# x0's later taps added by accumulating transfers, with a four-class inverse transform and earlier scatters

**Profiler page.** One profiled execution on the slowest core, in us unless ns is written; L12 is line 12 of the kernel. 1 busy time (PEld: TensorE's weight loads), 2 busy tenths in 40 slices (PEclk: granted clock), 3 DMA queues, 4 the chain that ended last, 5 costly groups with the idle time before them and its releaser, 6 DMA issues.

```text
span 583.9 us, 11116 instructions
## 1 busy us (share of the span) xinstructions
PE 526.2 (90%) x3164; PEld 459.3 (79%) x3165; DVE 459.6 (79%) x1063; ACT 372.2 (64%) x769; POOL 373.7 (64%) x337
## 2 busy tenths in 40 slices
PE   4999999999999999999887399999999998988754
PEld 2788887877778778787755399999999997988643
DVE  5869897989989899897889874555555988787853
ACT  4627476837668386584609165777777785876652
POOL 0082324786877878778676877776676776767730
PEclk9899999999999999999796699999999999999777
DMA  7629221562533424322983966666558998989984
GB/s 251 204 65 388 89 73 51 204 195 95 146 109 128 126 82 144 108 91 82 338 275 105 285 219 191 195 203 196 177 189 267 340 308 313 333 287 371 362 288 149
DMA packets 72375, 117.10 MB, mean 201 GB/s; under 512 B 10006, under 2 KB 54103, under 8 KB 72026
## 3 DMA queue, kind: packets, MB, share of 16 engines
q1 hardware_dynamic: 43114, 62.38, 34.3%
q0 software_dynamic: 21136, 45.76, 22.8%
q10 hardware_dynamic: 8080, 8.41, 4.1%
HBM read 72.87 MB, written 47.87 MB: 207 GB/s over the span
## 4 chain that ended last, share of the span: by engine, by line
PE 60%; DVE 20%; DMA 10%; ACT 5%; issue 3%; SPq 1%; POOL 1%; ACTq 0%; POOLq 0%; DVEq 0%
PE bank L796 10%; PE bank L887 9%; PE bank L984 6%; PE bank L986 6%; PE bank L985 6%; PE bank L944 4%; PE bank L828 4%; PE bank L774 4%; PE bank L1034 4%; DMA xt<-expert_rows 3%; DMA token_parts<-ty,goes 2%; DVE slot L1613 2%; PE bank L1007 2%; PE bank L936 2%; DVE stats L1387 2%
## 5 line engine op out<-in xcount | busy, mean ns | idle before, releaser
L743 POOL DMA_INDIRECT token_parts<-ty,goes x144 | 143.2, 994 | 57.7 <-issue 32.8
L715 POOL DMA_INDIRECT expert_rows<-row,slot x112 | 128.2, 1144 | 46.1 <-issue 30.7
L984 PE MATMUL bank<-w_hi,xtT_hi 128*128 x288 | 87.2, 303 | 8.9 <-DVE xtT_lo L1716 8.9
L986 PE MATMUL bank<-w_hi,xtT_lo 128*128 x288 | 81.2, 282 | 0.0
L985 PE MATMUL bank<-w_lo,xtT_hi 128*128 x288 | 80.9, 281 | 0.0
L774 PE MATMUL bank<-zt,mats 128*128 128x256 f32 x256 | 58.4, 383 | 5.1 <-DVE slot L1613 5.1
L984 PEld LDWEIGHTS bank<-w_hi,xtT_hi 128*128 128x128 f32 x288 | 54.6, 190 | 9.2 <-issue 9.1
L1254 ACT ACTIVATE ty<-bank,xt 128x256 f32<-128x256 f32 x144 | 60.4, 472 | 0.1
L887 PE MATMUL bank<-mats,Y 128*128 128x256 f32 x256 | 58.6, 388 | 0.8 <-DVE Y L1473 0.8
L774 PEld LDWEIGHTS bank<-zt,mats 128*128 128x128 f32 x256 | 47.8, 190 | 13.2 <-DVE slot L1613 7.2
L1716 DVE TENSOR_TENSOR xtT_lo<-bank,xtT_hi 128x512 fp32r<-128x512 f32 x72 | 49.3, 686 | 8.8 <-ACT xtT_hi L1243 8.8
(11 more groups left out here) (211 smaller groups left out, 1344.0 us busy)
## 6 DMA issues: line engine op xcount, KB each, us to landing
xt<-expert_rows SPq DMA_DIRECT2D x144, 129.0 KB, 2.6
row<-token_parts SPq DMA_DIRECT2D x21, 640.0 KB, 7.2
row_last<-token_parts SPq DMA_DIRECT2D x7, 640.0 KB, 6.1
xT<-in_xT SPq DMA_DIRECT2D x8, 512.0 KB, 4.1
xtok<-in_x SPq DMA_DIRECT2D x8, 512.0 KB, 3.4
w_hi<-in_w POOLq DMA_DIRECT2D x1, 4096.0 KB, 17.1
w_lo<-in_w SPq DMA_DIRECT2D x4, 1024.0 KB, 10.8
xT_hi<-in_xT POOLq DMA_DIRECT2D x7, 512.0 KB, 4.6
```

The costliest lines, as they stand in the source:

```text
L715: pool.indirect_dma_start(out=rows_d, out_offset=bass.IndirectOffsetOnAxis(ap=slot[q][:, n:n + 1], axis=0), in_=src[:, n // TOPK, n % TOPK ...
L743: pool.indirect_dma_start(out=parts_d, out_offset=bass.IndirectOffsetOnAxis(ap=goes[:, q_ * UNROLL + u:q_ * UNROLL + u + 1].bitcast(U32), ...
L984: te_.matmul(ps, x_hi, w_hi, start=first, stop=False)
L986: return te_.matmul(ps, x_lo, w_hi, start=False, stop=last)
```

**Starting point.**

| | before |
|---|---|
| median of the timed runs | 581.61 us |
| the profiled execution's own time | 585.71 us |
| its span | 583.9 us |
| PE busy | 526.2 us (90%) |
| DVE busy | 459.6 us (79%) |
| ACT busy | 372.2 us (64%) |
| POOL busy | 373.7 us (64%) |
| mean granted TensorE clock | 0.954 |

**Task.**

```python
u = x @ W_in + b_in                       # 256 -> 768
uc = short_conv(u, short_w, short_b)      # three taps: u[t-2]*w0 + u[t-1]*w1 + u[t]*w2 + b
x0, x1, v = split(uc, 3)
v = v * x1
v = causal_fft_conv(v, k, filter_bias)    # k from a small sine network
y = (v * x0) @ W_out + b_out
x = layernorm(x + y)
# mixture of 16 experts, 4 for each token, and a shared expert
w, e = top_k(softmax(x @ gate.T), 4); w /= sum(w)
x = layernorm(x + sum_k w_k * expert_{e_k}(x) + shared(x))
```

**Patch.** Four things are changed together.

- The two later taps of x0 are made by ScalarE into tiles of their own, and two transfers from SBUF to SBUF, issued by GpSimd, add them to x0 with the transfer's accumulate operation. The four GpSimd additions of a batch go.
- The inverse transform folds its frequencies once more: VectorE makes sums and differences of the two halves (four operations for f = 1 in place of two), and TensorE multiplies four classes of 128 output columns with 16 matrix products of 128x128x128, where there were 16 of 128x128x256. The gates and the shared expert's first product now stand ahead of the inverse on TensorE, and the x1 transposes between the fourth and fifth piece of the projection.
- The output bias is added by TensorE (a product with three bf16 rows) and no longer by GpSimd.
- Rows are scattered in groups of 4, 4 and 8 and not 8, 5 and 3, the second group in the same body as the first. VectorE's mean and variance use bn_aggr, its separate cast of the slots is gone, and its loop over the batches is written out.

```diff
-            def add_tap(i, q, c):
-                pool.wait_ge(act_tap, 2 * DC * i + DC + c + 1)
-                nc.gpsimd.tensor_tensor(out=x0[q][:, c, :], in0=x0[q][:, c, :], in1=prodA[:, c, :], op=ALU.add).then_inc(pool_conv, 1)
-            def add_newest(i, q, c):
-                pool.wait_ge(pool_conv, 2 * (DC * i + c) + 1)
-                nc.gpsimd.tensor_tensor(out=x0[q][:, c, :], in0=x0[q][:, c, :], in1=up[VC + c][:, 2:], op=ALU.add).then_inc(pool_conv, 1)
+            def add_taps(i, q):
+                pool.wait_ge(act_tap, 2 * DC * (i + 1))
+                pool.dma_start(x0[q][:, :, :], taps[:, :, :], accum_op=ALU.add).then_inc(x0_sum, 16)
+            def add_newest(i, q):
+                pool.wait_ge(x0_sum, 16 * (2 * i + 1))
+                pool.dma_start(x0[q][:, :, :], ups[:, VC:, 2:], accum_op=ALU.add).then_inc(x0_sum, 16)
...
                 if has_next(i):
-                    add_tap(i + 1, 1 - q, 0)
-                    add_newest(i + 1, 1 - q, 0)
-                    add_tap(i + 1, 1 - q, 1)
-                    pool.wait_ge(ln_var, i + 1)
-                    add_newest(i + 1, 1 - q, 1)
+                    add_taps(i + 1, 1 - q)
...
+                    if has_next(i):
+                        pool.wait_ge(act_row, TT * i - 2)
                     pool.sem_inc(pool_seen, 1)
                     scatters(i - 1, 1 - q, groups_of(i - 1)[0])
+                    if has_next(i):
+                        add_newest(i + 1, 1 - q)
+                        scatters(i - 1, 1 - q, groups_of(i - 1)[1])
...
-                        after(act, pool_conv, 2 * (DC * (i - 1) + n - VC + 1))
+                        after(act, x0_sum, 32 * i)
                     sc.activation(up[n][:, 2:], bank[n % 2][:, :], ACT.Identity, bias=b_in[:, m:m + 1]
...
+                for at, r in enumerate((3, 0, 1, 2)):
+                    if at < 2:
+                        pe_e.wait_ge(dve_Y, YN * (i + 1) - 1 + at)
+                    for c in range(DC):
+                        for part in range(2):
+                            kind = (part, 1, 1 - part, 0)[r]
+                            mm = te_.matmul(bank[4 + c][:, r * P:(r + 1) * P],
+                                            Y[:, kind, r % 2, part * D + c * P:part * D + (c + 1) * P],
+                                            inv[:, part, r * P:(r + 1) * P], start=(part == 0), stop=(part == 1))
...
+                    near, far = split(Y[:, 1, :, :]), prod[:, :, :, D:].rearrange("p h s d -> p s h d")
+                    dve.wait_ge(dve_Y, YN * i + 4)
+                    ve.tensor_tensor(split(Y[:, 0, :, :]), near, far, ALU.add).then_inc(dve_Y, 1)
+                    dve.wait_ge(dve_Y, YN * i + 5)
+                    ve.tensor_tensor(near, near, far, ALU.subtract).then_inc(dve_Y, 1)
...
-                ve.tensor_reduce(out=slot_f[:, :], in_=onehot[:, :, :, :].rearrange("p t k e -> p (t k) e"),
-                                 axis=AXX, op=ALU.add).then_inc(dve_slot, 1)
-                dve.wait_ge(dve_slot, n0 + 4)
-                ve.tensor_copy(slot[1 - q][:, :], slot_f[:, :]).then_inc(dve_slot, 1)
+                ve.tensor_reduce(out=slot[1 - q][:, :], in_=onehot[:, :, :, :].rearrange("p t k e -> p (t k) e"),
+                                 axis=AXX, op=ALU.max).then_inc(dve_slot, 1)
```

More of the change, by code:

```diff
@@ L44 @@
 NF = L // 2 // P
+QUAD = L // P
 HF = 64
@@ L78 @@
 LOW = 1024
-GROUPS = (range(8), range(8, 13), range(13, TT * TOPK))
+TERMS = 3
+GROUPS = (range(4), range(4, 8), range(8, TT * TOPK))
 END_GROUPS = ((range(5), range(5, 10), range(10, TT * TOPK)), tuple(range(n, n + TOPK) for n in range(0, TT * TOPK, TOPK)))
@@ L90, in shape_constants @@
     n = np.concatenate([np.arange(0, L, 2), np.arange(1, L, 2)])
-    ang = np.pi * np.outer(n, 2 * np.arange(L // 2) + 1) / (2 * L)
+    k = np.arange(P)
+    ang = np.pi * np.outer(n, 2 * np.concatenate([k, L // 2 - 1 - k]) + 1) / (2 * L)
     fwd = np.concatenate([np.cos(ang), -np.sin(ang)], 1)
-    inv = np.concatenate([np.cos(ang.T), -np.sin(ang.T)], 0) / L
+    out_at = np.arange(L).reshape(P, QUAD).T.reshape(-1)
+    ang = np.pi * np.outer(2 * k + 1, out_at) / (2 * L)
+    inv = np.concatenate([np.cos(ang), -np.sin(ang)], 0) / L
     t = np.arange(L, dtype=np.float32) / np.float32(L - 1)
@@ L160, in build @@
         fpar = sb("fpar", [HF, 4])
-        bout = sb("bout", [P, D])
+        bias_rows = sb("bias_rows", [TERMS, D], BF16)
+        eps = sb("eps", [P, 1])
         ident = sb("ident", [P, P])
@@ L181, in build @@
         var = sb("var", [P, TT])
-        mdiff = sb("mdiff", [P, TT])
-        msum = sb("msum", [P, TT])
+        mv = sb("mv", [P, TT, 2])
+        mean = mv[:, :, 0]
         sd = sb("sd", [P, TT])
@@ L218, in build @@
         decay, filt = x1
+        bout, bias_rest, bias_part = r[0:TERMS, 0, :], acc[0:TERMS, 0:TERMS - 1, :], acc[0:TERMS, TERMS - 1:, :]
+        bias_part = bias_part.rearrange("p t d -> p (t d)").bitcast(BF16)[:, 0:TERMS * D].rearrange("p (n d) -> p n d", d=D)
         cuts = sb("cuts", [P, NCLASS, E])
@@ L243, in as_read @@
                     return place
-            up = [ab_(f"up{q}", [P, L + 2]) for q in range(UC)]
+            ups = ab_("ups", [P, UC, L + 2])
+            up = [ups[:, n, :] for n in range(UC)]
             w_in_hi = ab_("w_in_hi", [P, DC, 3 * D], F32R)
@@ L264, in build @@
             x0 = [ab_(f"x0_{q}", [P, DC, L]) for q in range(2)]
-            Y = ab_("Y", [P, NF, 2, 2 * D])
-            mats = ab_("mats", [P, TT + 2 * NF, L])
+            Y = ab_("Y", [P, 2, 2, 2 * D])
+            mats = ab_("mats", [P, TT + 2, L])
             fwd, inv = mats[:, 0:TT, :], mats[:, TT:, :]
             yx = ab_("yx", [P, DC, L])
+            taps = ab_("taps", [P, DC, L])
         w13_lo = sb("w13_lo", [P, W13], F32R)
@@ L303, in build @@
         ld_xtok = sem("ld_xtok")
-        ln_bn, ln_mv, ln_var, ln_sd, ln_rstd, ln_nmr = (
-            sem(n) for n in ("ln_bn", "ln_mv", "ln_var", "ln_sd", "ln_rstd", "ln_nmr"))
+        ln_bn, ln_mv, ln_sd, ln_rstd, ln_nmr, sum_var = (
+            sem(n) for n in ("ln_bn", "ln_mv", "ln_sd", "ln_rstd", "ln_nmr", "sum_var"))
+        bias_split = sem("bias_split")
         k_mm, k_arg, k_sin, k_filt, k_fwd, k_even, k_sum, zeroed = (
@@ L315, in build @@
                              "dve_r", "dve_acc", "dve_slot", "dve_row"))
-        pool_xb, pool_conv, pool_seen, dve_seen = (sem(n) for n in ("pool_xb", "pool_conv", "pool_seen", "dve_seen"))
+        x0_sum, pool_seen, dve_seen = (sem(n) for n in ("x0_sum", "pool_seen", "dve_seen"))
         act_tap = sem("act_tap")
@@ L331, in build @@
         f_add, f_root, f_ob, end_stored = (sem(n) for n in ("f_add", "f_root", "f_ob", "end_stored"))
-        end_mv, end_var, end_root, end_rstd, end_nmr = (sem(n) for n in ("end_mv", "end_var", "end_root", "end_rstd", "end_nmr"))
+        end_mv, end_root, end_rstd, end_nmr = (sem(n) for n in ("end_mv", "end_root", "end_rstd", "end_nmr"))
         drain_sd, drain_rstd = sem("drain_sd"), sem("drain_rstd")
@@ L335, in build @@
         pe_sum, act_sum = sem("pe_sum"), sem("act_sum")
-        ARG_N, TOP_N, SLOT_N = 7, 2 * TT + 4, 5
+        ARG_N, TOP_N, SLOT_N, YN, ROW_N = 7, 2 * TT + 4, 4, 6, 2
         TAB_AT = ((0, 3, 7, 11), (17, 21, 25, 29))
-        ZEROED = 9 + UC
+        ZEROED = 10 + UC
+        BIAS_SPLIT = 8
         BATCH_ROWS = 16 * TT * TOPK
@@ L410, in x1_bank @@
         def x1_bank(i, c):
-            return c if is_end(i) else 6 + c
+            if is_end(i):
+                return c
+            return 4 + c if has_this(i) else 6 + c
         def zT_bank(i):
@@ L631, in rest_x @@
                                         op=ALU.subtract).then_inc(pool_xlo, 1)
[L633 to L638, removed]
-            def add_tap(i, q, c):
-                pool.wait_ge(act_tap, 2 * DC * i + DC + c + 1)
-                nc.gpsimd.tensor_tensor(out=x0[q][:, c, :], in0=x0[q][:, c, :], in1=prodA[:, c, :], op=ALU.add).then_inc(pool_conv, 1)
-            def add_newest(i, q, c):
-                pool.wait_ge(pool_conv, 2 * (DC * i + c) + 1)
-                nc.gpsimd.tensor_tensor(out=x0[q][:, c, :], in0=x0[q][:, c, :], in1=up[VC + c][:, 2:], op=ALU.add).then_inc(pool_conv, 1)
+            def add_taps(i, q):
[4 more added lines that the diff above has]
+                pool.dma_start(x0[q][:, :, :], ups[:, VC:, 2:], accum_op=ALU.add).then_inc(x0_sum, 16)
             round_x(1)
             pool.wait_ge(dve_z, DC)
-            for c in range(DC):
-                add_tap(0, 0, c)
-                add_newest(0, 0, c)
+            add_taps(0, 0)
             rest_x(1)
-            pool.wait_ge(ld_out, 32)
-            add_bias(0)
+            add_newest(0, 0)
             def body(i, q, h):
@@ L666, in body @@
                 third = not (is0(i) or is1(i))
+                if two_next(i):
+                    round_x(i + 2)
                 if third:
                     pool.wait_ge(pe_x1T, DC * i)
```

(176 more changed lines are left out.)

51 lines of the change are left out of this document (22 added, 29 removed).

**After the run.** Change in run time: +1.2%.

| | before | after |
|---|---|---|
| median of the timed runs | 583.34 us (11 runs, 579.87 to 586.73) | 589.74 us (11 runs, 587.59 to 595.96) |
| ratio to before, 95% interval | | 1.0116 [1.0079, 1.0153] |
| the profiled execution's own time | 585.71 us | 594.01 us |
| its span | 583.9 us | 592.2 us |
| PE busy | 526.2 us | 521.9 us |

The change makes the kernel 1.2% slower, although every engine but ScalarE has less to do. The lower mean clock is the first hint. (The profiled executions lie above their kernels' medians, before by 2.4 us and after by 4.3 us, so a single span is good to about 1%.)

A forecast was written before the change was run, and what follows sets the result against it. The prediction took TensorE to set the batch part's pace, with VectorE becoming the second limit; 2.5 us saved times 7 periods, some 18 us, with the expert part unchanged, gave 564 us, range 546 to 580 us.

The forecast's parts named there:

- 2.5 us a period over 7 periods: Batch part: the period falls from 36.0 to about 33.5 us, which times 7 periods gives some 18 us.
- The inverse at half length: TensorE, each batch: the inverse's 6.91 us with 256 columns a product halves to 3.5 us with 128.
- The end of the slot cast and of its stall: Each batch: VectorE's slot cast of 1.99 us goes, and with it most of a TensorE stall of about 1.3 us.
- The bias products: TensorE, each batch: the added products for the output bias cost some 0.5 us, an estimate.
- VectorE as the second limit, and the period of 33.5 us: Batch part: VectorE's work stays near 32 us a batch, z arrives late, and the period is about 33.5 us, not 32.
- TensorE's own work shrink by 4 us: Batch part: TensorE alone would give back about 4 us a batch.
- GpSimd has slack, so taking its additions away gains little: Batch part: taking GpSimd's x0 and bias additions away gains little by itself; no size given.
- The other side: Batch part: late 512 KB accumulating transfers hold up ScalarE and TensorE, 3 to 4 us more a batch, 590 us; slower: chance 0.12.

**Why the prediction was wrong.**

The main cause of the 1.2% is one hole in batch 0, worth 15.2 us. There VectorE got 7.4 us of new work on the path (4.9 us for splitting the output bias, done once, and 2.5 us for the extra fold); TensorE ran empty, and its clock went to half for the output projection and part of the next forward transform. With the bias splitting moved to an earlier place the kernel took 584.25 us, with TensorE kept busy by filler products 585.12 us, with both 579.68 us, for 589.74 us of the changed kernel and 583 us of the kernel before. A period, below, is the time from one batch's body to the next; yx is what the output projection multiplies, z what the next forward transform takes in.

- **The forecast** was 564 us, from 2.5 us a period over 7 periods. The step that failed is this sum: it took one steady period, multiplied it by the number of periods, and had no term for batch 0 or for the last bodies. Seven times 2.5 are 17.5 us. Measured: five periods gave 10.0 us, 2.0 each, batch 0 took 15.2, and the last bodies took another 0.9. Even with the hole repaired (early splitting and fillers together, 579.68 us) the kernel stayed 16 us above the forecast. The periods gave 7.5 us less than the 17.5, and the extra fold and the bias products still cost batch 0 about 4 us; the rest of the 16 us isn't sorted out.
- **The one-off work was in the change and wasn't priced.** VectorE splits the output bias once into its three bf16 rows (in the full diff, not in the lines shown of it), between z of batch 1 and yx of batch 0. In the kernel before, the chain of waits there goes through VectorE from 36.9 to 57.1 us without a break, so each microsecond added is on the path. In later periods VectorE's new work hides partly behind TensorE's; here nothing hides it.
- **The inverse at half length:** forecast 3.5 us, measured 3.6. Right. The end of the slot cast and of its stall of 1.0 to 1.3 us: right.
- **The bias products:** forecast 0.5 us, with no row behind it, measured 1.7 us a batch. The projection with them takes 5.15 us where it took 3.47: 0.21 us for each of the four products, and each group of four products behind one takes 1.06 us, where a quarter of 3.47 us is 0.87.
- **VectorE as the second limit, and the period of 33.5 us:** VectorE does hold TensorE up, by 0.5 to 0.7 us a batch in front of z's transposes. The forecast had TensorE's own work shrink by 4 us and VectorE take 1.5 of them back. The sum by the traces is -3.3 (inverse) - 1.3 (stall) + 1.7 (bias) + 0.3 (z's transposes) + 0.6 (wait for z), -2.0 us, and the five periods say -2.0 us. So the period of 33.8 us lies near the forecast partly by luck: the bias products cost 1.2 us more, the wait for VectorE 0.9 us less.
- **"GpSimd has slack, so taking its additions away gains little":** the record speaks against it. Part of VectorE's busy time in the kernel before was waiting: its slot cast of 1.98 us takes 0.17 us when GpSimd isn't adding. With two GpSimd additions put back for the transfers in the changed kernel, VectorE lost 7.3 us a batch.
- **The last bodies:** in batch 7's body the clock falls to half in both kernels. The change moved the gates and the shared expert's first product ahead of the inverse, into the slow stretch. The shared product before, behind the inverse, and after, ahead of it:

```profile
300.85 3.60 PE L944 MATMUL bank<-x1T,sw 128*128 128x512 f32 x8
```

```profile
291.64 5.67 PE L951 MATMUL bank<-x1T,sw 128*128 128x512 f32 x8
```

  This is read from the traces only; no run moved it back, so its share of the 0.9 us stays open.
- **The other side was seen, with another cause.** The prediction named 590 us by transfers that land late and hold up ScalarE and TensorE. They land in about 5 us and held up no engine but GpSimd, 3.0 us in the whole kernel. Putting GpSimd's additions back for them made the kernel 30 us slower, 619.91 us. That the measured 589.74 us meets that 590 us is chance.

The profiled execution of the kernel before took 2.4 us more than its median, that of the changed kernel 4.3 us more. So the shares above, taken inside the batch part of one execution each, can be off by some of that, and the medians decide.

The Trainium skill, page "TensorE: Matmul & The Clock Gate", section "Part 1: The HAM clock gate", says that the throttled state is the default and that activity releases it, with 1.2 and 2.4 GHz as its two states. The traces agree on the two states and on activity: away from the changes the grant of a 4 us stretch is 1.00 or 0.50, and the filler products, which only add activity, kept it at 1.00 in batch 0 and gave back 4.6 us.

**What to carry to other kernels.**

Price a change in the first and the last pass of a loop as well as in a steady one: work that is done once counts in full if it lands where one engine carries the path alone, and its price can double when TensorE's clock falls behind it. Before putting setup work somewhere, look for the idle time of its engine: 3.6 us lay free on VectorE 25 us earlier, and the splitting moved there, 5.5 us long with a wait for GpSimd in it, delayed VectorE's next products by less than 0.1 us. And when a transfer replaces GpSimd arithmetic, count what VectorE no longer waits for, not only GpSimd's own time.

**What the runs showed of the hardware.**

Some of VectorE's operations on SBUF, those with two inputs there and the casts, stood still while a GpSimd tensor operation ran, and ended with it. This case has it twice without an experiment. In the kernel before, the slot cast of 1.98 us starts at 206.82 and ends at 208.80 us, beside this GpSimd subtraction, which ends at 208.76 us:

```profile
206.41 2.35 POOL L630 TENSOR_TENSOR xT_lo<-xT,xT_hi 128x1024 fp32r<-128x1024 f32 x1 [1.07 <-DVE onehot L1607]
```

The last time the cast is made, with GpSimd free of such work, it takes 0.17 us. In the changed kernel the third bf16 copy of the bias takes 2.44 us beside a GpSimd subtraction that starts at 60.24 us and takes 2.33 us; the second took 0.37 us. So about 2 of the 4.9 us of bias splitting are a wait for GpSimd. And with GpSimd's additions put back, one operation grew from 0.39 to 5.18 us. The profile counts all of this as VectorE's busy time. Two kinds of operation did not slow down. In the kernel before, the four statistics operations of a batch, each with one input in SBUF, took 1.40 us together beside two GpSimd additions. And the two sums of acc, which read a bank, took 1.29 us together beside a GpSimd addition of 1.09 us, 0.65 us each.

The Trainium skill, page "SBUF — State Buffer", section "Who interferes with whom", says that a VectorE instruction with two SBUF inputs contends with a GpSimd instruction that reads SBUF, that copies and casts in a fast mode can do so too, and that the one that comes second waits for the whole of the other. The traces agree on which operations meet, with 5.18 us behind two GpSimd operations in a row as their longest case. They don't settle the order: in the run with the additions put back, the two VectorE operations that waited have recorded starts 0.2 and 0.4 us ahead of GpSimd's.

In the changed kernel an accumulating transfer of 512 KB inside SBUF took GpSimd about 0.95 us (from a whole tile) or 1.3 us (from rows with a stride) to issue and landed in 4.4 to 5.6 us, close to the 4.9 us of a converting load of the same size. In the runs with fillers single ones took up to 6.9 us.
